# Column normalisation, addition, row normalisation and store as one stage by chunks, with two additions on GpSimd

**Trace summary.** How to read it: one execution, slowest core, us unless ns; L and a number is a source line. 1 busy time by engine, 2 the same in 40 slices (tenths; PEclk the granted TensorE clock), 3 DMA queues, 4 the chain that set the end, 5 groups by cost and what they waited for, 6 DMA issues and landing times. The chain is left out here.

```text
span 9342.7 us, 114713 instructions
## 1 busy us (share of the span) xinstructions
PE 6721.1 (72%) x26625; PEld 4270.5 (46%) x26625; DVE 5370.9 (57%) x11510; ACT 2987.9 (32%) x6804; POOL 4890.8 (52%) x4954
## 2 busy tenths in 40 slices
PE   1799957777777778547777577775788888856563
PEld 0455533333333335435555455553566663434442
DVE  6322236766666665656666666667666664244446
ACT  0111114434434341235555355553333333200001
POOL 0777733333333330057777277772577770277771
PEclk6899978988988888867777777777899999976766
DMA  0333344444444441155555455553444443333331
GB/s 12 105 123 119 126 143 125 131 128 131 132 128 130 128 127 42 58 144 152 152 153 143 126 152 152 152 152 101 118 126 126 126 121 127 134 103 102 102 103 55
DMA packets 619002, 1123.77 MB, mean 120 GB/s; under 512 B 248838, under 2 KB 365007, under 8 KB 606047
## 3 DMA queue, kind: packets, MB, share of 16 engines
q0 software_dynamic: 251328, 663.04, 25.2%
q1 hardware_dynamic: 353151, 446.27, 15.0%
q10 hardware_dynamic: 14112, 9.64, 0.5%
HBM read 922.45 MB, written 196.02 MB: 120 GB/s over the span
## 5 line engine op out<-in xcount | busy, mean ns | idle before, releaser
L1906 POOL DMA_INDIRECT ga_got<-h_table,src_at x1664 | 1701.2, 1022 | 1201.9 <-POOLq L1781 549.0
L971 POOL DMA_INDIRECT hp_got<-kv_table,pair_step x832 | 798.1, 959 | 1454.8 <-PE hp_ps_u L1122 1162.0
L2043 PE MATMUL ga_ps_sum<-ga_got,ga_hot 128*128 128x264 f32 x3328 | 1132.0, 490 | 58.6 <-DVE ga_got L2118 30.0
L1341 POOL DMA_INDIRECT ag_got<-kr_table,pair_step x832 | 810.3, 974 | 657.5 <-ACTq L1320 404.2
L2653 POOL DMA_INDIRECT ml_got<-p_table,ml_at x832 | 826.8, 994 | 479.2 <-ACT ml_at L2664 242.9
L1356 PE MATMUL ag_sum<-ag_got,ag_hot 128*128 128x256 f32 x1664 | 626.7, 542 | 449.3 <-DMA ag_got<-kr_table,pair_step 409.9
L483 POOL DMA_INDIRECT sorted_rows<-step_w x782 | 751.3, 961 | 238.5 <-issue 238.5
L2043 PEld LDWEIGHTS ga_ps_sum<-ga_got,ga_hot 128*128 128x128 f32 x3328 | 732.1, 238 | 278.7 <-issue 85.7
L2137 DVE TENSOR_TENSOR acc<-acc,ga_ps_sum 128x264 f32 x1664 | 705.5, 424 | 262.4 <-PE ga_ps_sum L2043 145.3
L1092 PE MATMUL hp_ps_q<-hp_q_rows,hp_hotT 128*128 x1664 | 505.6, 456 | 391.1 <-ACT hp_hotT L1015 299.2
L1356 PEld LDWEIGHTS ag_sum<-ag_got,ag_hot 128*128 128x128 f32 x1664 | 428.9, 270 | 647.5 <-issue 412.7
(11 more groups left out here) (442 smaller groups left out, 11464.6 us busy)
## 6 DMA issues: line engine op xcount, KB each, us to landing
ga_place<-place_ext SPq DMA_DIRECT2D x416, 256.0 KB
kv_table<-acc SPq DMA_DIRECT2D x49, 2048.0 KB, 7.3
hp_place<-place_ext SPq DMA_DIRECT2D x208, 256.0 KB, 4.6
kr_table<-rp_p_out SPq DMA_DIRECT2D x49, 1024.0 KB, 3.8
ga_got<-h_table,src_at POOLq DMA_INDIRECT x1664, 2.8
ml_attr<-in_edge_attr SPq DMA_DIRECT2D x832, 32.0 KB
hp_got<-kv_table,pair_step POOLq DMA_INDIRECT x832, 3.8
ml_got<-p_table,ml_at POOLq DMA_INDIRECT x832
```

What stands on the lines that cost most here:

```text
L971: pool.indirect_dma_start(got[:, slot(g) + q, 0:2 * D], None, k.kv_table, bass.IndirectOffsetOnAxis(ap=k.pair_step[:, s:s + 1], axis=0))\
L1341: pool.indirect_dma_start(got[:, kk % WAYS, q, 0:table_row], None, table, bass.IndirectOffsetOnAxis(ap=numbers[:, s:s + 1], axis=0)).then_ ...
L1906: pool.indirect_dma_start(got[:, slot(g) + q, :], None, k.h_table, bass.IndirectOffsetOnAxis(ap=k.src_at[:, s:s + 1], axis=0))\
L2043: mm(p_sum[:, q, 0:HROW], hot[:, g % 4, q, :], got[:, slot(g) + q, :], start=True, stop=True)\
```

**Old kernel.**

| | us |
|---|---|
| median of three executions | 9327.06 |
| the profiled execution | 9344.54 |
| its span in the trace | 9342.7 |

**Computes.**

```python
def _layernorm(x, axis=-1, eps=1e-05):
    m = jnp.mean(x, axis=axis, keepdims=True)
    v = jnp.var(x, axis=axis, keepdims=True)
    return (x - m) / jnp.sqrt(v + eps)
...
    def _L3_gnn_ref(h, weight, gamma, beta, src, dst, rel):
        all_h = jnp.einsum('ni,rio->nro', h, weight)
        msg = all_h[src, rel]
        agg = jax.ops.segment_sum(msg, dst, num_segments=h.shape[0])
        mean = jnp.mean(agg, axis=0)
        var = jnp.mean(jnp.square(agg - mean), axis=0)
        out = (agg - mean) * jax.lax.rsqrt(var + BN_EPS) * gamma + beta
        return out
...
    x = _layernorm(x + _L3_gnn_ref(x, L3_gnn_weight, L3_gnn_gamma, L3_gnn_beta, src, dst, edge_type_8), axis=-1)
    return x
```

**Change tried.**

`norm_columns` and the last call of `norm_rows` become one stage, `last_norms`. Column sums, centring, squares and factor stay. GpSimd adds beta to the chunks of the nodes while the column sums are taken. After the factor, VectorE multiplies a chunk, GpSimd adds it to the nodes, VectorE takes mean and variance of each row with `bn_stats` and `bn_aggr`, ScalarE the root of a chunk, VectorE the reciprocal and a shift, and ScalarE scales each tile with one activation; the chunk is then stored. The chunks are staggered over the engines.

```diff
-def norm_columns(nc, k):
+def last_norms(nc, k):
...
+        @block.gpsimd
+        def _(pool):
+            pool.wait_ge(s_scale, 32)
+            for c in range(CHUNKS):
+                pool.tensor_tensor(x[:, chunk(c), :], x[:, chunk(c), :], wide(both[:, 1, :]), ALU.add).then_inc(s_beta, 1)
+            for c in range(CHUNKS):
+                pool.wait_ge(s_beta, c + 1)
+                pool.wait_ge(s_scaled, c + 1)
+                pool.tensor_tensor(x[:, chunk(c), :], x[:, chunk(c), :], acc[:, chunk(c), :], ALU.add).then_inc(s_whole, 1)
...
+            for c in range(CHUNKS + 1):
+                if c < CHUNKS:
+                    act.wait_ge(s_pair, c + 1)
+                    A(root[:, chunk(c)], pair[:, chunk(c), 1], ACT.Sqrt, bias=eps_col[:, 1:2]).then_inc(s_rows, 1)
+                if c:
+                    act.wait_ge(s_shift, c)
+                    for t in range((c - 1) * CH, c * CH):
+                        ins = A(x[:, t, :], x[:, t, :], ACT.Identity, bias=shift[:, t:t + 1], scale=root[:, t:t + 1])
+                    ins.then_inc(s_done, 1)
...
-            dve.wait_ge(s_squares, chunks)
-            for c in range(chunks):
-                t = slice(c * CH, (c + 1) * CH)
-                link(v.tensor_tensor(acc[:, t, :], acc[:, t, :], wide(factor[:]), ALU.mult))
-                link(v.tensor_tensor(acc[:, t, :], acc[:, t, :], wide(both[:, 1, :]), ALU.add))
+            def measure(c):
+                dve.wait_ge(s_whole, c + 1)
+                if c >= 2:
+                    dve.wait_ge(s_pair, c - 1)
+                for i in range(CH):
+                    ins = v.bn_stats(stats[:, c % 2, i, :], x[:, c * CH + i, :])
+                ins.then_inc(s_stats, 1)
+                dve.wait_ge(s_stats, c + 1)
+                for i in range(CH):
+                    ins = v.bn_aggr(pair[:, c * CH + i, :], stats[:, c % 2, i, :])
+                ins.then_inc(s_pair, 1)
+
+            def invert(c):
+                dve.wait_ge(s_rows, c + 1)
+                v.reciprocal(root[:, chunk(c)], root[:, chunk(c)]).then_inc(s_inverse, 1)
+                dve.wait_ge(s_inverse, c + 1)
+                v.scalar_tensor_tensor(shift[:, chunk(c)], pair[:, chunk(c), 0], -1.0, root[:, chunk(c)], ALU.mult, ALU.mult).then_inc(s_shift, 1)
+
+            for c in range(CHUNKS + 2):
+                if c < CHUNKS:
+                    if c == 0:
+                        dve.wait_ge(s_squares, CHUNKS)
+                    v.tensor_tensor(acc[:, chunk(c), :], acc[:, chunk(c), :], wide(factor[:]), ALU.mult).then_inc(s_scaled, 1)
+                if 1 <= c <= CHUNKS:
+                    measure(c - 1)
+                if c >= 2:
+                    invert(c - 2)
...
-        norm_columns(nc, k)
-        norm_rows(nc, k, "n4", k.x_now[:], 1e-5, other=acc, store=k.out)
+        last_norms(nc, k)
```

More of the change, by code:

```diff
@@ L2774, in _ @@
             add(groups - 1, (groups - 1) % 2)
-def norm_columns(nc, k):
-    CH = 7
-    chunks = T // CH
+def last_norms(nc, k):
     full = N // P
+    acc = k.acc[:, :, 0:D]
+    x = k.x_now[:]
     with ExitStack() as ctx:
-        sb = lambda n, s, d=fp32: ctx.enter_context(nc.sbuf_tensor("bn_" + n, s, d))
-        sem = lambda n: (k.semaphore("bn_" + n))
+        sb = lambda n, s, d=fp32: ctx.enter_context(nc.sbuf_tensor("ln_" + n, s, d))
+        sem = lambda n: k.semaphore("ln_" + n)
         square = sb("square", [P, 2, CH, D])
@@ L2790, in norm_columns @@
         factor = sb("factor", [P, D])
[L2791 to L2795, removed]
+        eps_col = sb("eps", [P, 2])
+        stats = sb("stats", [P, 2, CH, 6])
+        pair = sb("pair", [P, T, 2])
@@ new lines, in last_norms @@
+        root = sb("root", [P, T])
+        shift = sb("shift", [P, T])
+        ps = ctx.enter_context(nc.psum_tensor("ln_ps", [P, 2, 512], fp32))
+        s_scale, s_ch, s_sum, s_centred, s_square, s_squares, s_root, s_eps, s_beta, s_scaled, s_whole = (
+            sem(n) for n in ("scale", "ch", "sum", "centred", "square_s", "squares", "root_s", "epss", "beta", "scaled", "whole"))
+        s_stats, s_pair, s_rows, s_inverse, s_shift, s_done, s_out = (
+            sem(n) for n in ("stats_s", "pair_s", "rows", "inverse", "shift_s", "done", "out"))
@@ L2796, in norm_columns @@
         block = ctx.enter_context(nc.Block())
+        wide = lambda a: a.unsqueeze(1).to_broadcast([P, CH, D])
+        chunk = lambda c: slice(c * CH, (c + 1) * CH)
         @block.sync
         def _(sp):
-            sp.dma_start(both[:, 0, :], k.L3_gamma.partition_broadcast(P)).then_inc(s_scale, 16)
-            sp.dma_start(both[:, 1, :], k.L3_beta.partition_broadcast(P)).then_inc(s_scale, 16)
+            for m, a in enumerate((k.L3_gamma, k.L3_beta)):
+                sp.dma_start(both[:, m, :], a.partition_broadcast(P)).then_inc(s_scale, 16)
+            for c in range(CHUNKS):
+                sp.wait_ge(s_done, c + 1)
+                lo, hi = c * CH, min((c + 1) * CH, full)
+                sp.dma_start(k.out[lo * P:hi * P, :].rearrange("(t p) d -> p t d", p=P), x[:, lo:hi, :]).then_inc(s_out, 16)
+            sp.dma_start(k.out[full * P:N, :], x[0:N - full * P, full, :]).then_inc(s_out, 16)
+            sp.wait_ge(s_out, 16 * (CHUNKS + 1))
@@ L2812, in _ @@
             ins.then_inc(s_sum, 1)
-            for c in range(chunks):
+            for c in range(CHUNKS):
                 pe.wait_ge(s_square, c + 1)
-                for t in range(CH):
-                    ins = add(ps[:, 1, 0:D], square[:, c % 2, t, :], c * CH + t)
+                for i in range(CH):
+                    ins = add(ps[:, 1, 0:D], square[:, c % 2, i, :], c * CH + i)
                 ins.then_inc(s_squares, 1)
@@ L2820, in _ @@
         def _(act):
-            for c in range(chunks):
+            A = nc.scalar.activation
+            for c in range(CHUNKS):
                 act.wait_ge(s_centred, c + 1)
@@ L2825, in _ @@
                     act.wait_ge(s_squares, c - 1)
-                nc.scalar.activation(square[:, c % 2, :, :], acc[:, c * CH:(c + 1) * CH, :], ACT.Square).then_inc(s_square, 1)
-            act.wait_ge(s_squares, chunks)
+                A(square[:, c % 2, :, :], acc[:, chunk(c), :], ACT.Square).then_inc(s_square, 1)
+            act.wait_ge(s_squares, CHUNKS)
             act.wait_ge(s_eps, 1)
-            nc.scalar.activation(factor[:], ps[:, 1, 0:D], ACT.Sqrt, bias=eps_col[:], scale=1.0 / N).then_inc(s_root, 1)
+            A(factor[:], ps[:, 1, 0:D], ACT.Sqrt, bias=eps_col[:, 0:1], scale=1.0 / N).then_inc(s_root, 1)
+            for c in range(CHUNKS + 1):
[7 more added lines that the diff above has]
+                    ins.then_inc(s_done, 1)
         @block.vector
@@ L2835, in _ @@
             v.memset(eps_col[:], 1e-5).then_inc(s_eps, 1)
-            wide = lambda a: a.unsqueeze(1).to_broadcast([P, CH, D])
             dve.wait_ge(s_sum, 1)
             link(v.tensor_scalar(mean[:], ps[:, 0, 0:D], 1.0 / N, None, ALU.mult))
-            for c in range(chunks):
-                t = slice(c * CH, (c + 1) * CH)
-                v.tensor_tensor(acc[:, t, :], acc[:, t, :], wide(mean[:]), ALU.subtract).then_inc(s_centred, 1)
+            for c in range(CHUNKS):
+                v.tensor_tensor(acc[:, chunk(c), :], acc[:, chunk(c), :], wide(mean[:]), ALU.subtract).then_inc(s_centred, 1)
             dve.wait_ge(s_root, 1)
```

**After the run.** The edit saved 0.53% of the run time.

The changed kernel took 9282.23 us (median of five executions, 9276.19 to 9285.59). Five executions of the kernel before had a median of 9335.16 us (9315.26 to 9343.64). The medians are 52.9 us apart. The ratio over all these executions is 0.9947, with a 95% interval of 0.9932 to 0.9961; of 9335.16 us that is 49.5 us less (36 to 63): faster.

What follows compares the result with a forecast made beforehand. VectorE alone was taken to bound the kernel behind the column factor: 45 + 2 + 6.5 + 7 = 60.5 us in place of 112.8, about 52 us less, 48 after a 4 us allowance; 9279 us, 8 times in 10 between 9258 and 9302.

Steps and rivals of the forecast that it cites:

- VectorE bounds the rear, and 112.8 us become 60.5: Factor to the end: VectorE alone sets the pace; 45 + 2 + 6.5 + 7 = 60.5 us in place of 112.8.
- The statistics of a chunk: Behind the factor, on VectorE: seven bn_stats and seven bn_aggr per chunk, 7 x (0.409 + 0.149) = 3.9 us.
- 6.4 us: VectorE's cost per chunk behind the factor: multiplication, statistics, some 0.5 us for reciprocal and shift; seven chunks cost 45 us.
- From the factor to the last statistics: VectorE's seven chunks behind the factor, 45 us, plus about 2 us once at the first chunk.
- A slow GpSimd as the way to no gain: Fourteen GpSimd additions of about 10.7 us, not the estimated 4.1, would leave 9327 us; within 0.3% had chance 0.09.
- additions of 8.2 us: GpSimd's addition per chunk at twice the estimate: the stage would still save some 38 us.
- About 2 us lost once, at the first chunk: Behind the factor: GpSimd's second addition fits inside VectorE's time per chunk, costing about 2 us only at the first chunk.
- Everything ahead of the factor stays as it is, the beta additions being hidden: Ahead of the factor nothing changes; GpSimd's beta additions lie under the column sums and squares, some 55 us long.
- The 4 us that the prediction allowed: Allowance for GpSimd and VectorE disturbing each other, taking the gain from about 52 us to 48.
- ScalarE needs 2.9 us per chunk: Last scaling on ScalarE: 7 x 0.41 = 2.9 us per chunk, so it keeps up with VectorE.
- From the last statistics to the end of the span: Root, reciprocal and two chunks of activations, about 6.5 us, then the last store, 7 us.

**Why the prediction was right, and where its steps missed.**

Predicted were 9279 us, 48 us less, in a range of 9258 to 9302; measured were 9282.23 us and 49.5 us less (36 to 63). The stage itself, from the first column sum to the end of the span, went from 166.1 to 117.4 us: its front, up to the first multiplication by the column factor, from 53.3 to 57.6, its rear, behind that, from 112.8 to 59.8.

**The main cause** is that VectorE, which set the pace behind the column factor (its longest idle times there were 0.6 us where two stages meet and 0.4 us at the root), makes fewer full passes of about 2.0 us per chunk in that stretch. The runs divide the 53.0 us. With nothing but the row statistics changed (bn_stats and bn_aggr in place of sum, centring and sum of squares, root and scaling chunk by chunk) the stretch took 88.6 us: 24.2 us less, of which 4.4 us lie behind the last scaling, as the stores begin earlier. With the two stages merged as well and beta added to the nodes under the column sums, all on VectorE, it took 73.3 us: 15.3 us less, of which beta's seven passes are 14.2 us. With the last scaling on ScalarE it took 64.9 us: 8.4 us less. With the two additions on GpSimd, which is the whole change, 59.8 us: 5.1 us less, but ahead of the factor GpSimd's beta additions cost 4.3 us. So GpSimd brings next to nothing: the whole stage took 117.8 us without it and 117.4 us with it. Ahead of the factor the kernel before and the three without GpSimd took 51.4 to 53.3 us, each 7.1 us more than TensorE's two rounds of sums; one round of 98 matmuls took 21.39 us where the granted clock was 1.00, and 24.4 us where it was 0.87.

**VectorE bounds the rear, and 112.8 us become 60.5**: measured 59.8 us. The size came out; that VectorE alone sets the pace held only in part. The statistics of a chunk were put at 3.9 us by the length of single instructions; seven bn_stats and seven bn_aggr one behind the other overlap and take 2.4 + 0.5 = 2.9 us. VectorE's own work is thus 5.1 us per chunk, where 6.4 us were forecast: without GpSimd a chunk took 7.26 us, 2.1 of them for the addition. Against that, waiting for GpSimd had no term in the 6.4 us: the shift, 0.17 us of work, took 1.1 us in five chunks, until GpSimd's addition ended. From one chunk to the next it came to 6.07 us, which is GpSimd's addition of 3.96 us and VectorE's multiplication in turn: GpSimd was idle for 2.1 us, waiting for the multiplication. From the factor to the last statistics 45.0 us passed where 47 were forecast. That statistics put too high and a wait put at nothing nearly cancel is luck.

**A slow GpSimd as the way to no gain**: an addition of 128 x 1792 was estimated at 4.1 us and took 3.96 us when it was not held up, far from the 10.7 us that would have used up the gain. The Trainium skill, GPSIMD Engine Reference, section 3.1, has 4497 ns for an addition of 2048 columns, which would be an estimate of 3.9 us here; the trace agrees. For additions of 8.2 us a saving of 38 us was given; fourteen of them end 14 x 2.5 = 35 us earlier than at 10.7 us, so by that reckoning it is 35.

**About 2 us lost once, at the first chunk**: VectorE waited 3.85 us ahead of the first statistics. GpSimd's first addition behind the factor, let go when VectorE was in its second multiplication, took 5.60 us in place of 3.96.

**Everything ahead of the factor stays as it is, the beta additions being hidden**: this step failed. They began at 9168.81 us of the span and ran to 9198.1 us, but the column mean was ready at 9189.1; the first two centring instructions took 5.2 and 5.8 us in place of 2.0, and the squares waited. The front grew from 53.3 to 57.6 us. With only the beta additions put on VectorE it was 53.3 us again. The 4 us that the prediction allowed for the two engines disturbing each other happens to be of that size, but it was named for no place: that 48 us were forecast and 48.7 us lie in this stage is in part luck.

**ScalarE needs 2.9 us per chunk**: it needed 3.55 us, as seven activations with scale and shift took 0.51 us each in a row. That is still less than VectorE's 6.07 us, so it cost time only at the end, where the activations of two chunks ran for 6.98 us. From the last statistics to the end of the span there were 14.8 us, where 13.5 were forecast: 7.65 us to the end of the activations in place of 6.5, and 7.2 in place of 7 behind them, for the last stores.

What makes VectorE and GpSimd disturb each other is an exclusion. The shift is an instruction of 128 x 7 values with two inputs in SBUF. With it moved to 0.3 us behind the start of a GpSimd addition, and no instruction added, it took 3.66 us and ended with that addition, while the reciprocal of as many values, with one input, took 0.18 us beside it; the stage behind the factor grew from 59.8 to 72.8 us. The Trainium skill, SBUF — State Buffer, section "Who interferes with whom", states that a VectorE instruction with two SBUF inputs and a GpSimd instruction that reads SBUF lock each other out, and that the second to issue waits for the first to finish; the trace agrees to within 0.03 us. Seven bn_stats, with one input each, took 2.37 us beside a GpSimd addition and 2.38 us without one.

Whole times do not order the variants in one stage: the ratios to the kernel before, 0.9947 for the change, 0.9956 without GpSimd and 0.9956 with the last scaling on VectorE too, have overlapping intervals. What is said of a few us rests on one trace of each kernel, and in these the stage began anywhere from 9151 to 9177 us.

**What to carry to other kernels.**

Where one engine sets the pace, count its full passes first: a statistics instruction that replaces three passes, and work moved into a stretch where that engine idles anyway, gave 39.5 of the 53.0 us behind the column factor with no work handed to another engine. Before giving an addition to GpSimd, look at what VectorE does meanwhile: instructions with two SBUF inputs waited here for the end of the GpSimd addition, however small they were (3.66 us for 0.17 us of work), so place them where GpSimd is idle. With only the second addition left to GpSimd, and beta added by VectorE under the column sums, the stage took 112.8 us against 117.4 with both on GpSimd, in one trace of each.

**What the runs showed of the hardware that was not expected.**

- Held up, an instruction is shown as long and busy, not as idle time: VectorE's shift of 128 x 7 values took 0.17, 1.11 or 3.66 us, by where GpSimd's addition stood.
- The exclusion works in both directions: GpSimd additions of 3.96 us took 5.60 and 5.76 us when a VectorE multiplication or centring of 2.0 us had come first.
- Small instructions in a row cost less than their shown length: bn_stats is shown with 406 ns, and seven end after 2.37 us, 0.34 us each.
